# Which 32 lanes a load or store of the inverse stage covers: every fourth lane in place of 32 neighbours

### What is the reference?

```python
def reference(x, w0, bias0, w1, gamma, beta, running_mean, running_var):
    # layer 0: modes 96..159 in both directions are mixed over the channels
    g = group_norm(x, 16 groups)
    X = dht2d(g); Xr = flip_periodic(X)              # cut to the middle 64 x 64
    total = einsum('bixy,ioxy->boxy', (Xc + Xrc) / 2, w0) \
          + einsum('bixy,ioxy->boxy', (Xc - Xrc) / 2, flip_periodic(w0))
    x = x + dht2d(pad(total), is_inverse=True) + bias0
    # layer 1: binarized convolution, batch norm with given statistics, relu
    xb, wb = sign(group_norm(x)), sign(sign(w1) + 0.01)
    out = conv3x3(xb, wb, padding=1)
    inv = gamma / sqrt(running_var + 1e-5)
    return x + relu(out * inv + (beta - running_mean * inv))
```

### Which lines change?

The four transfers of a chunk are cut in another way, for loads and for stores. Before, transfer r covers row r of all 32 channels, lanes 32r to 32r + 31. After, transfer r covers all four rows of the channels r, r + 4, r + 8, ..., lanes r, r + 4, ..., r + 124. Each lane holds the same data as before, 8 KB of it in one piece, and there are as many transfers of the same size. The DRAM side had the dimensions (32 channels, 8 blocks, 256) and has now (4 rows, 8 channels, 8 blocks, 256), where the 8 blocks and the 256 columns are contiguous.

```diff
-        rows = lambda t, b, r, k: t[b, :, :, :].rearrange("c r n w -> r c n w")[r][:, k * CB:(k + 1) * CB, :]
+        rows = lambda t, b, r, k: t[b, :, :, :].rearrange("(c m) r n w -> m r c n w", m=4)[r][:, :, k * CB:(k + 1) * CB, :]
...
                     for r in range(4):
-                        sp.dma_start(y[32 * r:32 * r + 32, k, :, :], rows(x, 2 * j + i, r, k)).then_inc(x_in[k], 16)
+                        sp.dma_start(y[r:128:4, k, :, :], rows(x, 2 * j + i, r, k)).then_inc(x_in[k], 16)
...
                     for r in (1, 2, 3, 0):
-                        nc.scalar.dma_start(rows(out, 2 * j + i, r, k), y[32 * r:32 * r + 32, k, :, :]).then_inc(out_done[k], 64 // 4)
+                        nc.scalar.dma_start(rows(out, 2 * j + i, r, k), y[r:128:4, k, :, :]).then_inc(out_done[k], 64 // 4)
```

### What does the profiler show before the change?

The page is one execution under the profiler, slowest core; times in us unless marked ns, Lnnn a source line. Parts: engine busy times, 40 slices in busy tenths (PEclk is TensorE's granted clock), DMA queues, the critical chain, the costliest instruction groups (busy, mean ns, idle before and its releaser), DMA issues. The chain is left out here.

```text
span 2175.8 us, 63281 instructions
## 1 busy us (share of the span) xinstructions
PE 1485.3 (68%) x25430; PEld 1072.8 (49%) x25430; DVE 1758.1 (81%) x2753; ACT 1299.0 (60%) x1187; POOL 743.9 (34%) x308
## 2 busy tenths in 40 slices
PE   0046655766666666444876888788888888778876
PEld 0046655666665665344874444444444444444442
DVE  7699989989898995111238999799898989989986
ACT  1577777777677784011224766566666756657765
POOL 0078878878787885000002101121110211121000
PEclk9977778767677777555797999899999989999998
DMA  7975656556565655787237999999999999999999
GB/s 310 363 246 195 204 191 201 179 188 203 196 204 175 201 203 187 222 299 266 72 126 173 305 321 322 293 304 328 293 313 296 333 283 311 323 286 321 330 322 280
DMA packets 193971, 552.99 MB, mean 254 GB/s; under 512 B 34720, under 2 KB 69664, under 8 KB 157856
## 3 DMA queue, kind: packets, MB, share of 16 engines
q1 hardware_dynamic: 164000, 405.61, 59.7%
q10 hardware_dynamic: 29696, 143.31, 18.9%
HBM read 346.56 MB, written 168.96 MB: 237 GB/s over the span
## 5 line engine op out<-in xcount | busy, mean ns | idle before, releaser
L429 POOL TENSOR_TENSOR g_lo<-x_or_w,g_hi 128x2048 f16<-128x2048 f32 x128 | 519.6, 4081 | 0.6 <-DVE g_hi L370 0.6
L1170 PE MATMUL c_ps<-whole,taps 128*32 128x512 bf16 x3120 | 417.8, 398 | 96.8 <-DMA split<-whole 89.4
L1170 PE MATMUL c_ps<-split,taps 128*32 128x512 bf16 (+2 forms) x3168 | 418.2, 391 | 0.0
L1031 DVE SCALAR_TENSOR_TENSOR y<-w_ps,out_scale,y 128x512 f32<-128x512 f32 x512 | 359.1, 739 | 67.6 <-PE w_ps L1142 55.5
L940 POOL TENSOR_TENSOR zin<-z_raw,nothing 128x1024 f16<-128x1024 f16 (+1 forms) x45 | 149.0, 3336 | 720.0 <-DMA z_raw<-zfreq 720.0
L1083 ACT ACTIVATE whole<-y,cut_now 128x2048 bf16<-128x2048 f32 x128 | 256.7, 2005 | 220.5 <-DVE y L1031 153.2
L1089 ACT ACTIVATE act_out<-c_ps,bn_shift,inv 128x1024 f32<-128x1024 f32 x256 | 305.6, 1195 | 108.5 <-PE c_ps L1170 74.7
L1038 DVE SCALAR_TENSOR_TENSOR y<-act_out,cols,y 128x1024 f32<-128x1024 f32 x256 | 340.6, 1331 | 22.3 <-ACT act_out L1089 13.8
L1142 PE MATMUL w_ps<-iw,zrow 128*128 128x256 f16 (+1 forms) x2048 | 297.3, 286 | 46.1 <-issue 29.3
L524 PE MATMUL y_ps<-bh,g_hi 128*128 128x68 f16 x4096 | 300.3, 225 | 40.7 <-issue 24.0
L341 DVE BATCH_NORM_STATS2 st<-x_or_w 128x6 f32<-128x512 f32 x512 | 309.6, 677 | 10.7 <-DMA x_or_w<-x 10.1
(11 more groups left out here) (78 smaller groups left out, 1850.1 us busy)
## 6 DMA issues: line engine op xcount, KB each, us to landing
x_or_w<-x SPq DMA_DIRECT2D x128, 1024.0 KB, 5.3
y<-x SPq DMA_DIRECT2D x512, 256.0 KB, 6.7
out<-y ACTq DMA_DIRECT2D x512, 256.0 KB, 6.6
x_or_w<-w_pairs SPq DMA_DIRECT2D x64, 512.0 KB, 7.2
split<-whole SPq DMA_DIRECT2D x96, 258.0 KB, 8.5
s<-spec SPq DMA_DIRECT2D x64, 260.0 KB, 4.6
wt<-w SPq DMA_DIRECT2D x8, 2048.0 KB, 22.8
w_pairs<-w_piece SPq DMA_DIRECT2D x16, 1024.0 KB, 4.1
```

What stands on the lines that cost most here:

```text
L429: nc.gpsimd.tensor_tensor(g_lo[:, k % 2, half_of(h), :], xin[:, k, half_of(h), :], g_hi[:, k % 2, half_of(h), :], ALU.subtract).then_inc(l ...
L1031: nc.vector.scalar_tensor_tensor(out=s, in0=w_ps[q % 2][:, :, :], scalar=out_scale[:, :], in1=s, op0=ALU.mult, op1=ALU.add).then_inc(y_don ...
L1170: ins = nc.tensor.matmul(c_ps[q][32 * r:32 * r + 32, to:to + m, :], taps[lanes, r, kx, :], tile[lanes, b:b + m, kx:kx + W], start=kx == 0, ...
```

### How long did it take before?

| what | before |
|---|---|
| median of three runs | 2172.28 us (2166.0 to 2178.11) |
| the profiled execution, its own time | 2177.82 us |
| its span | 2175.8 us |
| granted TensorE clock, mean | 0.837 |
| busy: VectorE, TensorE, ScalarE | 1758.1, 1485.3, 1299.0 us |
| DMA queue q1 (SyncE) | 405.61 MB, 59.7% of 16 engines' span |
| DMA queue q10 (ScalarE) | 143.31 MB, 18.9% of 16 engines' span |
| `y<-x`, issues, KB each, issue to landing | 512, 256.0, 6.7 us |
| `out<-y`, issues, KB each, issue to landing | 512, 256.0, 6.6 us |

### Did it help?

Run time went up by 75.8%.

| what | before | after |
|---|---|---|
| median | 2170.52 us (2166.0 to 2178.11, 4 runs) | 3816.95 us (3806.03 to 3822.11, 4 runs) |
| ratio, 95% interval | | 1.7575, 1.752 to 1.763 |
| span of the profiled execution | 2175.8 us | 3815.6 us |
| granted TensorE clock, mean | 0.837 | 0.697 |

All of it lies in the inverse stage. This is busy time by stretch of the kernel after, with the columns of the earlier trace rows: us, then PE, PEld, DVE, ACT, POOL, the granted clock, the DMA share, GB/s.

The account below looks back on a forecast made before the run. DMA engines were to bound the inverse stage, with loads and stores on four: 67.1 MB each at 25 GB/s, 2,680 us, plus 90 us for other transfers and 1,190 us ahead of it, about 3,960 us, range 3,650 to 4,400.

Parts of the forecast that it names:

- The inverse stage is set by the DMA engines: Inverse stage, from about 1,190 us to the end: DMA engines busy all the time at 314 GB/s, VectorE 183 of 200 us.
- A transfer is dealt out along its outermost dimension: Inverse-stage loads and stores: a DRAM side that begins with 4 leaves a transfer four engines, instead of 16.
- The transfers share the same four engines: Inverse-stage loads and stores: the same four engines each time, 67.1 MB on each; twelve only carry the rest.
- The sum: Whole kernel: 2,680 us for loads and stores, 90 us for other transfers, 1,190 us ahead of the stage: about 3,960 us.
- the rate of one engine: Inverse stage, each of four engines: 25 GB/s taken, between 21.8 (2,690 us above it not assumed; 3,080 us) and 26.9 (2,490 us).
- A second term: Inverse stage, the other transfers: a sixteenth of 32 MB on each engine, adding 90 us.
- Waits hide behind the transfers: Inverse stage: waits add no time of their own, since loads are issued three chunks ahead.
- The way to the other side: Inverse stage: 16 engines kept, spread lanes collide less, VectorE binds, time near 2,090 us; faster was given 0.08.

### Why was the prediction right, and which terms were off?

The main cause is that the DRAM side of each load and store now begins with a dimension of 4, so that each transfer runs on 4 DMA engines in place of 16, and by the rates all of them on the same four: the inverse stage ran at 119 GB/s where there were 308. With the lanes put back and only this DRAM side left, the kernel took 3802.65 us. The forecast was 3,960 us (3,650 to 4,400) and 88% for slower; 3,816.95 us were measured, 1.7575 times before (1.752 to 1.763).

- **The inverse stage is set by the DMA engines.** Right: before the change their share was 1.00 at 308 GB/s in it. The first 1,180 us did not change.
- **A transfer is dealt out along its outermost dimension, 4 now.** This was a condition that no row of before could show, and it held. The stores' packets went from 48 to 36 each, 32 rows and one for each engine. With the lanes put back and only the DRAM side written with 4, 8 or 16 outermost, a store had 36, 40 or 48 packets and the kernel took 3802.65, 2630.24 or 2200.33 us, one run each. With the lanes of the change and 32 outermost in DRAM it took 2134.93 us. The Trainium skill, DMA: Bandwidth & Descriptors, section "Why a DMA increments its semaphore by 16 and not by 1", says that the count of engines is the largest up to 16 that divides both sides' slowest dimensions, and that they are the lowest-numbered ones; for sides of 32 and 4, 8 or 16 the packets agree with the count.
- **The transfers share the same four engines.** Two figures bear it out. The stores' packets took 12.3% of sixteen engines' time, and the loads carry the same bytes; at the same rate that is 24.6% together, where four engines busy all the time are 25%. And the loads alone on four engines cost 747 us where loads and stores cost about 1,640. No view tells the engines' numbers.
- **The sum.** The stage was forecast at 2,770 us and took 2,626 (1,190 to 3,816 us), which is the 143 us by which the forecast was high. The mis-sized term is the rate of one engine. The forecast took 25 GB/s, between the 21.8 that the stores showed under full load and the 26.9 of the weight loads. The DMA view of the kernel after from 1500 to 3500 us gives the measured one:

```profile
DMA packets 40215, 235.15 MB, mean 118 GB/s; under 512 B 5550, under 2 KB 6318, under 8 KB 15404
...
y<-x SPq DMA_DIRECT2D x388, 256.0 KB
out<-y ACTq DMA_DIRECT2D x385, 256.0 KB
```

  These 773 transfers are 202.6 MB, a quarter of it on each of the four engines, and a sixteenth of the other 32.5 MB comes to it: 52.7 MB in 2,000 us, 26.3 GB/s. The stores alone show the same step, 26.1 GB/s for an engine (134.23 MB in 12.3% of 16 x 2,616 us) in place of 21.8. What held sixteen engines below that is not shown. A second term was slightly off the other way: the forecast had 32 MB and 90 us for the transfers that stay on 16 engines. 32 MB is what the queue moved less all 512 loads, but only 480 of them were issued in that stretch; by their own issues the other transfers are 41 MB, 2.6 MB and about 100 us for each engine. The 26.9 for the upper rate came from the commonest slice of the weight loads, 431 GB/s, and not from the best, as some show 449.
- **Waits hide behind the transfers.** Nearly right: 26.3 of 26.9 GB/s leaves 2% for everything else. The chain of waits names the shifted copy of the signs (`split<-whole`, 35% of the span, landing after 41.7 us instead of 8.6), which was not changed. It is a symptom: with the stores taken off the four engines and the loads and that copy left where they were, the kernel took 2928.12 us. The bytes on the four engines give 2,860; had the wait of the copy behind the loads been the cause, nearly all of the loss should have stayed, about 3,600 us.
- **The way to the other side.** The forecast's rival had the transfers keep 16 engines and the spread lanes collide less, so that VectorE sets the pace. Its condition, 16 engines kept, did not hold, but the gain is there in part. Where the DRAM order kept 16 engines, every fourth lane took 2134.93 us and neighbouring lanes 2174.53; the stores' packets took 36.6% of 934 us in place of 39.4% of 976 on 16 engines, 24.5 GB/s for each in place of 21.8, and VectorE was busy 190 of 200 us, with the DMA share at 0.96. The forecast for that case was 2,090 us: the gain was 40 us and not 80, and why it stopped there is not settled. The Trainium skill, SBUF — State Buffer, section "Door 1: The DMA port swizzle", has lanes 0 to 31 on 8 of the 16 ports and all 128 on 16; by its formula every fourth lane of 128 reaches all 16. The shorter packet times and landings (5.1 for 6.8 us) agree with that direction; no view here shows a port.

What the clock did reads as a consequence. Its mean fell to 0.697, and to 0.66 or 0.67 in the stage, but TensorE was busy only 82 of 200 us there and waited for transfers. No run changed the clock by itself.

### What carries over to other kernels?

When a transfer's access pattern is rewritten, look at the outermost dimension of both sides, not only at bytes, row length and lanes: 32 rows written as 4 x 8 in DRAM cost 1,646 us, and the lanes that were the point of the change gained 40 us once the DRAM side was a single step of 32. Divide a queue's packets by its transfers: here that is rows plus engines, so 36 in place of 48 gives the number of engines away. A low DMA share beside transfers that everything waits for meant few engines here, and not a lack of work; and a transfer that the chain names may only stand in a queue behind the one that is at fault.

### What was not expected of the hardware?

- The four engines ran at 26.3 GB/s each with loads and stores on both queues at once, close to the 26.9 of pure loads on sixteen, while sixteen engines in the same stage made 19.3 each (308 / 16). With eight it was 24.7 (an eighth of 201.3 MB and a sixteenth of 32.8 MB in the 1,100 us from 1400 to 2500). Part of the gap is the other transfers, which have many small packets: before, they were 41 of 302 MB but, if a load costs what a store does, about a fifth of the engines' time. Of four engines' bytes they are only 2.0 in 52.7 MB.
- The queue that issues is held up too. For the kernel after, between 2000 and 2200 us, these are the issues of loads and stores (ns, minimum, median, maximum); before, between 1500 and 1600 us, a load's issue took 0.471 us in the median:

```profile
L900 SPq DMA_DIRECT2D y<-x x40: 534/1950/4159, 2001.0 to 2191.8; - x40
...
L1095 ACTq DMA_DIRECT2D out<-y x36: 551/551/660, 2019.8 to 2186.7; - x36
```

  Loads back up on SyncE's queue and stores don't on ScalarE's; why the two differ is not known.
